# Two-layer graph networks on one core: layer 1 of the second network one pass later, its rows shuffled by DMA and turned by VectorE

### What does this kernel compute?

```python
def layer(h, params):                       # network 1, two layers
    u = jnp.einsum('bid,bjd->bij', h, h) / temper
    a = jax.nn.softmax(u, axis=-1)
    delta = a * adjacency_matrix
    attn = delta / (jnp.sum(delta, axis=-1, keepdims=True) + 1e-10)
    hl, hs, hr = h @ wl.T + b_l, h @ ws.T + b_s, h @ wr.T + b_r
    ctx = (attn * upper) @ hl + diag(attn)[..., None] * hs + (attn * lower) @ hr
    o = (ctx - mean) / jnp.sqrt(var + 1e-12) * g + beta
    return (jax.nn.relu(o), None)
...
x = _layernorm(x + network0(x, adj, ...))
x = _layernorm(x + network1(x, adj, ...))   # x: 128 graphs, 64 nodes, 384 features, float32
```

### What does the change do?

In the second network the passes come in another order: a step does layer 0 of its group 0, layer 1 of group 1 of the step before, layer 0 of its group 1, layer 1 of its group 0. Two other passes, instead of one, now lie between the layers of a group. The second and the next to last pass of the whole network are exceptions (`hurried`): there only one lies between. `head` and `split_t` are gone. In their place sixteen DMAs copy the output of layer 0 from O[0] into XB as 32 x 32 blocks (in a hurried pass eight of them are issued by ScalarE), VectorE turns the blocks into XT, ScalarE applies ReLU to XT in place and copies it to the high half, and GpSimd makes the low half.

```diff
-                    if following(k)[0]:
-                        head(*ahead)
...
+            def shuffle(step, g, it, k):
+
+                if hurried(it, k):
+                    sp.wait_ge(xt_made, (nth(it, k) + 1) * KC)
+                sp.wait_ge(o_ready, step * PAIR + g + 1)
+                for q in range(SHARED if hurried(it, k) else P // BLOCK):
+                    for a in range(P // BLOCK):
+                        sp.dma_start(shuffled[q * BLOCK:(q + 1) * BLOCK, a], piece(a, q)).then_inc(xs_in, 16)
...
+            def step(it, last=False):
+                turned(it, 1)
+                load_xb(it, 1)
+                if not last:
+                    sp.wait_ge(a_free[0], it + 1)
+                    load_a(it + 1, 0)
+                sp.wait_ge(x_free[0], it)
+                load_x(it, 0)
+                store(it - 1, 0)
+
+                shuffle(it, 0, it, 2)
+
+                if not last:
+                    turned(it, 3)
+                    load_xb(it + 1, 0)
...
+                store(it - 1, 1)
+
+                shuffle(it, 1, *((it, 3) if last else (it + 1, 0)))
...
             def split_x(it, k):                      # ScalarE
+                if l:
+                    step, g = group(it, k)
+                    for c in range(KC):
+                        act.wait_ge(xt_made, n * KC + (c + 1))
+                        act.activation(XT[:, c, :], XT[:, c, :], ACT.Relu).then_inc(relu_done, 1)
                 for c in range(KC):
...
+                    act.activation(h[:, 0, c, :], src[c], ACT.Copy).then_inc(ht_hi, 1)
...
+            def split_x(it, k):                      # GpSimd
+                n, h = nth(it, k), HT[half(it, k)]
                 for c in range(KC):
+                    pool.wait_ge(ht_hi, n * KC + (c + 1))
+                    pool.tensor_tensor(h[:, 1, c, :], XT[:, c, :], as_f32(h[:, 0, c, :]), ALU.subtract).then_inc(ht_lo, 1)
...
+            def turn_x(it, k, chunks=range(KC)):
+                step, g = group(it, k)
+                if 0 in chunks:
+                    if layer(k):
+                        dve.wait_ge(xs_in, (step * PAIR + g + 1) * XS_IN)
+                    else:
+                        dve.wait_ge(xb_in, (step * PAIR + g) * XB_IN)
+                    dve.wait_ge(ht_lo, nth(it, k) * KC)
+                for c in chunks:
+                    src = turning[:, c] if layer(k) else loaded[:, c]
+                    dve.transpose(XT[:, c, :], src).then_inc(xt_made, 1)
...
+                    if haste:                        # VectorE, a hurried pass
+                        variance(it, *before)
+                        centre(*before, range(GT))
+                        scale(it, *before, range(GT), ended)
+                    early = on and not opening and not haste
+                    if early:
+                        turn_x(*behind(it, k), range(0, 1))
+                    add_bias(it, k, 0, (UPPER,))
+                    if early:
+                        turn_x(*behind(it, k), range(1, KC))
+                    add_bias(it, k, 0, (LOWER,))
...
                     add_bias(it, k, 2)
                     diagonal(it, k)
+                    if haste:
+                        turn_x(*behind(it, k))
+                    add_bias(it, k, 3)
```

More of the change, by code:

```diff
@@ L814, in network1 @@
     UPPER, LOWER, SELF = range(3)
[L815 to L828, removed]
     BT = 2
@@ L831, in network1, with known, layer, half @@
     SLOTS = 4
+    TILES = [(t, m) for t in range(GT) for m in (UPPER, LOWER, SELF)]
+    JOBS = len(TILES) + GT
+    order = []
+    for k in range(INST):
+        order += [("R", k, tile) for tile in TILES] + [("C", k, t) for t in range(GT)]
+    jobs = Plan(order, order, [], skips=[("C", k, 0) for k in range(PAIR)])
+    def known(it, step):
+        return isinstance(it, int) and it == step
+    def layer(k):
+        return k % LAYERS
+    def half(it, k):
+        if known(it, 0) and k == 0:
+            return 0
+        return 1 if known(it, STEPS) else 1 - layer(k)
+    def rows(it, k):
+        return O[0] if known(it, STEPS) else O[layer(k)]
+    def group(it, k):
+        return (it - 1 if k == 1 else it), (0, 1, 1, 0)[k]
+    def nth(it, k):
+        if known(it, 0):
+            return k - (k > 1)
+        if known(it, STEPS):
+            return LAYERS * GROUPS - 1
+        return it * INST + (k - 1)
+    def behind(it, k):
+        if known(it, 0) and k == 0:
+            return 0, 2
+        if known(it, STEPS - 1) and k == INST - 1:
+            return STEPS, 1
+        return (it + 1, 0) if k == INST - 1 else (it, k + 1)
+    def previous(it, k):
+        if known(it, 0) and k == 2:
+            return 0, 0
+        if known(it, STEPS):
+            return STEPS - 1, INST - 1
+        return (it - 1, INST - 1) if k == 0 else (it, k - 1)
+    def absent(it, k):
+        return JOBS if known(it, 0) and k == 0 or known(it, STEPS - 1) and k == INST - 1 else 0
+    def hurried(it, k):
+        return known(it, 0) and k == 2 or known(it, STEPS - 1) and k == INST - 1
+    STEP_KS, FIRST_KS, LAST_KS = range(INST), (0, 2, 3), (1,)
     ctx = ExitStack()
@@ L891, in network1, with piece @@
         xbg = x.rearrange("(g r i) (c q j) -> g q i c r j", r=GT * P // BLOCK, i=BLOCK, q=P // BLOCK, j=BLOCK)
-        XB_DMAS = P // BLOCK
+        XB_IN, XS_IN = P // BLOCK * 16, (P // BLOCK) ** 2 * 16
+        loaded = XB[:, :, :]
+        shuffled = flat(XB[:, :, :]).rearrange("p (a r j) -> p a r j", a=P // BLOCK, j=BLOCK)
+        SHARED = P // BLOCK // 2
+        def piece(a, q):
+            part = O[0][a * BLOCK:(a + 1) * BLOCK, :, :].rearrange("i t (c q j) -> i (t c) q j", q=P // BLOCK, j=BLOCK)
+            return part[:, :, q]
+        turning = flat(XB[:, :, :]).rearrange("p (a t c j) -> p c t a j", a=P // BLOCK, t=GT, j=BLOCK)
         block = ctx.enter_context(nc.Block())
@@ L925, in _ @@
                 sp.wait_ge(core.stored[g], core.all_stored - g * 16)
+            sp.wait_ge(a_free[0], 1)
+            load_a(1, 0)
             sp.wait_ge(o_out, 1)
[L927 to L946, removed]
+            sp.dma_start(xg[GROUPS - 1], O[1][:, :, :]).then_inc(stored, 16)
+            sp.wait_ge(a_free[1], 1)
+            load_a(1, 1)
+            shuffle(0, 0, 0, 2)
+            turned(0, 3)
+            load_xb(1, 0)
+            shuffle(0, 1, 1, 0)
+            sp.wait_ge(stored, 16)
+            def step(it, last=False):
[11 more added lines that the diff above has]
+                    load_xb(it + 1, 0)
+                    sp.wait_ge(a_free[1], it + 1)
+                    load_a(it + 1, 1)
+                sp.wait_ge(x_free[1], it + 1)
+                load_x(it, 1)
+                store(it - 1, 1)
+                shuffle(it, 1, *((it, 3) if last else (it + 1, 0)))
+            with sp.Fori(1, STEPS - 1, 1) as it:
+                step(it)
+            step(STEPS - 1, last=True)
+            store(STEPS - 1, 0)
+            store(STEPS - 1, 1, O[0])
+            sp.wait_ge(stored, (GROUPS + 1) * 16)
         @block.tensor
@@ L998, in turn, with project, combine @@
                 last.then_inc(et_full, 1)
-            def project(it, l, g, t, which=(UPPER, LOWER, SELF)):
+            def project(it, k, t, which=(UPPER, LOWER, SELF)):
+                l, h = layer(k), HT[half(it, k)]
                 for m in which:
-                    ps = start(("R", l, g, (t, m)), it)
+                    ps = start(("R", k, (t, m)), it)
                     for c in range(KC):
                         for j, (a, b) in enumerate(TERMS):
-                            last = pe.matmul(ps[:, 0:D], lhsT=HT[g][:, a, c, t * P:(t + 1) * P],
+                            last = pe.matmul(ps[:, 0:D], lhsT=h[:, a, c, t * P:(t + 1) * P],
                                              rhs=W[l][m][b][:, c, :], start=(c == 0 and j == 0), stop=(c == KC - 1 and j == 2))
                     last.then_inc(bank_full, 1)
-            def combine(it, l, g, tiles):
-                n = it * INST + (l * PAIR + g)
+            def combine(it, k, tiles):
+                n = nth(it, k)
                 pe.wait_ge(p_lo, n + 2)
                 for t in tiles:
-                    ps = start(("C", l, g, t), it)
+                    ps = start(("C", k, t), it)
                     pe.wait_ge(hl_lo, n * (2 * GT) + (2 * t + 2 + SLOTS))
@@ L1018, in combine, with body @@
                                              start=(side == UPPER and j == 0), stop=(side == LOWER and j == 2))
[L1019 to L1027, removed]
+                    last.then_inc(bank_full, 1 + (absent(it, k) if t == GT - 1 else 0))
+            def body(it, ks):
+                for k in ks:
+                    on = not known(it, STEPS)
+                    project(it, k, 0, (UPPER,))
+                    if known(it, 0) and k == 0:
                         pe.wait_ge(identr_made, 1)
                         pe.wait_ge(cross_made, 1)
-                        scores(0, 0, 0)
```

(246 more changed lines are left out.)

278 lines of the change are left out of this document (79 added, 199 removed).

### Where does the old version spend its time?

One profiled execution on the slowest core, in us unless ns is written; L12 is line 12 of the kernel. 1 busy time (PEld: TensorE's weight loads), 2 busy tenths in 40 slices (PEclk: granted clock), 3 DMA queues, 4 the chain that ended last, 5 costly groups with the idle time before them and its releaser, 6 DMA issues. The chain is left out here.

```text
span 1721.8 us, 31190 instructions
## 1 busy us (share of the span) xinstructions
PE 1680.1 (98%) x9758; PEld 1599.3 (93%) x9758; DVE 1307.8 (76%) x3062; ACT 723.4 (42%) x1654; POOL 933.5 (54%) x965
## 2 busy tenths in 40 slices
PE   9999999999999999999799999999999999999994
PEld 7989989999999999999699999999999999999994
DVE  5676775866767676775678887988888888888877
ACT  4243343334334333343344444544454454454442
POOL 5354454535435344444465756657566665656743
PEclk9999999999999999999899999999999999999997
DMA  8012120211202112120331130311303013130201
GB/s 264 12 62 62 41 83 3 76 43 40 82 3 82 40 58 61 40 62 26 86 82 20 56 62 19 79 18 55 61 25 87 4 55 61 37 79 2 72 1 37
DMA packets 167287, 91.94 MB, mean 53 GB/s; under 512 B 121664, under 2 KB 161088, under 8 KB 167232
## 3 DMA queue, kind: packets, MB, share of 16 engines
q1 hardware_dynamic: 167232, 91.25, 19.1%
HBM read 66.06 MB, written 25.17 MB: 53 GB/s over the span
## 5 line engine op out<-in xcount | busy, mean ns | idle before, releaser
L1005 PE MATMUL core_bank<-core_w,n_ht 128*128 128x384 f32 x3456 | 619.8, 336 | 2.8 <-DVE n_hb L1311 2.8
L1005 PEld LDWEIGHTS core_bank<-core_w,n_ht 128*128 128x128 f32 x3456 | 600.4, 188 | 3.1 <-DVE n_hb L1311 3.1
L331 PE MATMUL core_bank<-n_ht,core_w 128*128 128x512 f32 x1728 | 407.4, 392 | 1.1 <-DVE core_w L611 1.1
L331 PEld LDWEIGHTS core_bank<-n_ht,core_w 128*128 128x128 f32 x1728 | 325.2, 189 | 67.5 <-POOL n_ht L517 1.8
L1190 POOL TENSOR_TENSOR n_hl<-n_hb,n_hl 128x384 fp32r<-128x384 f32 x256 | 271.6, 1083 | 75.1 <-ACT n_hl L1108 75.1
L555 POOL TENSOR_TENSOR n_hl<-n_hb,n_hl 128x384 fp32r<-128x384 f32 x128 | 119.6, 945 | 207.2 <-ACT n_hl L441 207.2
L652 DVE TENSOR_TENSOR n_n<-core_bank,n_n 128x512 fp32r<-128x512 f32 x192 | 131.8, 688 | 113.2 <-ACT n_n L425 111.8
L354 PE MATMUL core_bank<-core_w,n_ht 128*128 128x384 f32 x1152 | 215.4, 337 | 0.0
L1108 ACT ACTIVATE n_hl<-n_hb 128x384 fp32r<-128x384 f32 x256 | 128.2, 521 | 203.7 <-DVE n_hb L1311 201.8
L425 ACT ACTIVATE n_n<-core_bank 128x512 fp32r<-128x512 f32 x192 | 114.3, 596 | 231.7 <-PE core_bank L331 231.7
L354 PEld LDWEIGHTS core_bank<-core_w,n_ht 128*128 128x128 f32 x1152 | 200.0, 188 | 2.5
(11 more groups left out here) (124 smaller groups left out, 2371.5 us busy)
## 6 DMA issues: line engine op xcount, KB each, us to landing
n_f<-in_x_t SPq DMA_DIRECT2D x48, 256.0 KB, 4.1
core_x<-in_x SPq DMA_DIRECT2D x16, 768.0 KB, 4.6
x<-core_o SPq DMA_DIRECT2D x16, 768.0 KB, 3.7
core_x<-x SPq DMA_DIRECT2D x16, 768.0 KB, 4.5
out<-core_o SPq DMA_DIRECT2D x16, 768.0 KB, 3.6
n_xb<-x SPq DMA_DIRECT2D x60, 192.0 KB, 4.0
core_a<-in_adj SPq DMA_DIRECT2D x32, 64.0 KB, 3.0
n_at<-in_adj_t SPq DMA_DIRECT2D x32, 64.0 KB, 3.0
```

Of the source, the lines that this page charges most:

```text
L331: last = pe.matmul(ps[:, :], lhsT=W[l][side][a][:, k, c * P:(c + 1) * P], rhs=HT[g][b][:, k, :], start=(k == 0 and j == 0), stop=(k == KC ...
L1005: last = pe.matmul(ps[:, 0:D], lhsT=HT[g][:, a, c, t * P:(t + 1) * P], rhs=W[l][m][b][:, c, :], start=(c == 0 and j == 0), stop=(c == KC - ...
```

### How long did it take before?

| what | value |
|---|---|
| median of three runs | 1722.0 us (1721.45 to 1723.4) |
| profiled execution, time | 1723.51 us |
| profiled execution, span | 1721.8 us |
| PE busy, whole span | 1680.1 us (98%) |
| DVE busy | 1307.8 us (76%) |
| ACT busy | 723.4 us (42%) |
| POOL busy | 933.5 us (54%) |
| share of PE in the chain that ended last | 38% |
| high part of XT on ScalarE (L1071), one | 621 ns |
| low part of a turned block on VectorE (L1291), one | 685 ns |

### What was predicted before the run?

The prediction took TensorE to bound the second network: 1722.0 us less 21.0 us of removed transposes plus 10.5 us for two hurried passes gives 1711.5 us, between 1703 and 1726.

### What happened to the run time?

Change in run time: +1.0%.

The changed kernel took 1736.8 us (median of five runs, 1736.36 to 1746.38) against 1722.0 us before (also the median of five, 1721.45 to 1723.4): the ratio is 1.0104, with a 95% interval of 1.0074 to 1.0134. It is slower by about 15 us where 1711.5 us were forecast.

A forecast was written before the change was run, and what follows sets the result against it.

The forecast's parts named there:

- the two hurried passes: Second and next-to-last passes of the second network: 4 to 7 us added per pass, about 10.5 us in all.
- only TensorE's own stream was to count: Second network: TensorE, busy 99.97 of 100 us, sets the time as long as the other engines keep up.
- VectorE would stay level: Layer-1 work per chunk: VectorE gives up a 685 ns low half and gets a 681 ns transpose instead.
- the forecast gain: Whole kernel: time falls from 1722.0 to 1711.5 us; chance of faster by over 0.2% put at 0.73.
- TensorE sets the time: Ahead of 16 layer-1 passes: twelve transposes of 1.31 us in the chain removed each time, saving 21.0 us.
- In the usual pass nothing waits for the shuffled copy: Usual layer-1 passes: copy has over 10 us to land, moving 768 KB takes about 5 us; no wait.
- The rival: Sixteen layer-1 passes: slow DMA issue makes VectorE starve TensorE 2 us each, about 1740 us; slower by over 0.2%: 0.15.

### Why was the prediction wrong?

The step of the forecast that failed is this: outside the two hurried passes only TensorE's own stream was to count, since VectorE would stay level and keep up, so waits in the other passes were put down at nothing. Five of those passes, each the first after a jump back of the loop, took 30.1 to 31.3 us where 26.0 us are enough, which is 23.0 us in the profiled execution. The main cause is the place of VectorE's loop in its instruction stream, which the forecast did not look at. The change removed instructions ahead of the loop and in it, and the body came to lie across four blocks of 128 instructions instead of three. Each of the five jumps back then loads code by DMA while VectorE stands still for about 3 us where it stood for 0.45 us. With 82 idle instructions put ahead of the loop, so that it begins relative to the blocks where it began before, the changed kernel took 1721.79 us instead of 1736.8; with 40, a number that leaves it across four blocks, it took 1739.41 us; and 40 of them ahead of the old kernel's loop raised that one from 1722.17 us, its median beside it, to 1734.22 us. The Trainium skill, page "Runtime: NRT & Kernel Launch", section "Instruction fetch mechanics", says that a taken branch whose target is outside the current two-page window of 16 KiB blocks forces a DMA fetch before execution can go on. The trace agrees with the stall on the jump (2.9 to 3.1 us); its fetches for VectorE, though, are of 8 KB, and bodies that lie within three of them went without any, while those across four loaded all of it anew.

With the code placed well the forecast gain did not come either: 1721.79 us is what the old kernel takes (1722.17 us). The 21 us saved were spent again, 16.8 us in the two hurried passes, put down at 10.5 us, and some 3 us in others.

Point by point:

- *TensorE sets the time, so taking 16 x 1.31 us of transposes away saves 21.0 us.* The saving was there: the sixteen passes of 27.0 us fell to the 25.6 us of the others.
- *In the usual pass nothing waits for the shuffled copy.* This held nearly: with the code placed well TensorE was busy 499.02 of 500 us between 1090 and 1590 us. Among the fourteen usual passes of layer 1 VectorE stood for the blocks twice, 0.9 us near the network's beginning and 0.2 us near its end.
- *VectorE stays level, since a transpose of 681 ns replaces a low half of 685 ns.* The exchange was level (a transpose took 690 ns), VectorE was not. It was busy 463.0 of 500 us with the code placed well, and 424.4 us before. The scaling rose from 797 to 1261 ns, about 36 of these 39 us by an estimate from some 79 scalings, because it now runs beside GpSimd's added low halves, which rose from 1294 to 1605 ns. No run takes the two apart, but the single operations do. With nothing on GpSimd beside it one scaling took 603 ns (12 of them, old kernel) and 615 ns (4, changed kernel with the code placed well); beside the split of projections 825 ns on average in the old kernel; beside a low half alone 1409 ns (46, changed kernel). The Trainium skill, page "GPSIMD Engine Reference", section "Specifications", says that GpSimd shares its SBUF interfaces with VectorE and contends with VectorE instructions that have two SBUF inputs. The scaling is one, since it reads O and beta from SBUF, and the trace agrees.
- *How that met the gap.* The transposes moved into the passes that already carry the residual and the statistics. VectorE is busy 27.0 us in each of these, against 25.6 us of TensorE, and 20.7 us in the ones between; in the old kernel it was busy 22.6 us in the pass after a jump and 23.5 us in the fullest. So the changed kernel passes the gap on whole. With 40 idle instructions, at two jumps at which the granted clock stayed at 1.00, the gap was 2.6 and 2.7 us longer than with the code placed well, and so was the pass. In the old kernel a gap longer by 2.5 to 2.7 us cost 1.8 to 2.0 us. The rest of the 4.1 to 5.3 us per jump in the changed kernel's profiled execution is clock: behind the wait the granted clock fell to 0.82 and 0.71, at another jump to 0.50 and 0.56, and eighteen matmuls that take 3.39 us at full clock took up to 5.55 us.
- *The two hurried passes cost 4 to 7 us each, 10.5 us together, because the input of the next pass comes 27 to 30 us into the pass and TensorE wants it after about 22.* The mechanism was right and the size too small: they cost 7.0 and 10.5 us in the changed kernel, 17.5 us, and 16.8 us with the code placed well. The waits were not what was undersized. The input came 22.5 and 25.0 us into the pass, TensorE wanted it after 19.4 and 20.4 us, and in the second it had stood 0.8 us for a bank. What was undersized is what follows the wait: from the first scores to the next pass it took 11.7 and 12.1 us instead of 8.0 us, and in it the granted clock was 0.50 (910 to 915 us and 1664 to 1668 us). The DMAs had their part in both, the waits and what follows. One took about 0.65 us of its engine's time to issue, eight on ScalarE held up its own splits by 5.7 us, and in the second hurried pass VectorE stood 2.5 us waiting for the last block (2.9 us in the changed kernel). Without the shuffles in these two passes the time was 7.8 us less, and the clock did not fall.
- *The rival: the small DMAs issue so slowly that VectorE starves TensorE in every layer-1 pass, about 1740 us.* The number came near, the reason was another: sixteen issues took 10.7 us in a usual pass and landed in time.

The sum with what was measured: 1722 - 21.0 + 16.8 (the hurried passes with the code placed well) = 1717.8 us. Some 2 us come from longer passes after a jump and at the loop's entry, and 1.0 us from the opening pass (28.1 us instead of 27.1). That gives 1720.8 us; 1721.79 us were measured, so about 1 us is not accounted for, less than the ten executions differ (1718.32 to 1723.16 us). The badly placed code adds 15 us to that, which gives the 1736.8 us.

What stays open: why the granted clock falls for longer at one jump than at the next. It is what tells the executions of the changed kernel apart: the three between 1736.36 and 1736.8 us had a mean granted clock of 0.981 or 0.982, the two of 1744.61 and 1746.38 us one of 0.978 and 0.977. No run isolates it. Nor was the number of blocks varied beyond three and four: in the second network the body lay within three blocks at one place (the old kernel, and the changed one with 82 idle instructions) and across four at three places. That three blocks are the limit is an inference from these and from the first network's loop, which fits in three and fetched nothing.

### What carries over to other kernels?

A loop on an engine has a place as well as a length: after any change to an engine's instruction count, compare the instruction fetches and the gap at each jump back, for a "same work, other order" change can pay or gain several microseconds per turn for it (1.8 to 5.3 us here). A gap put down to "issue" at a jump, with a fetch inside it, was code loading here; a few idle instructions ahead of the loop show it, and may cure it. And how much of such a gap reaches the slowest engine depends on the other's fullest pass, not on its mean: with VectorE busy 22.6 us of 25.9 us in the pass after a jump, 1.8 to 2.0 of some 2.6 us got through; with 27.0 us of work there, all of it did.

### What was not expected of the hardware?

- A jump back cost VectorE 0.44 us with the code at hand and 2.9 to 3.2 us with it fetched. The fetches were 8 KB each, 128 instructions apart, 22 in 500 us.
- The same gap cost TensorE 2.6 and 2.7 us per jump where its granted clock stayed at 1.00, and up to 5.3 us where it fell to 0.50 for a while behind the wait.
- A DMA of 48 KB in 128-byte pieces took 0.62 us of its engine's queue to issue (median; 0.59 to 1.69 us), and one of 192 KB 0.85 us (0.59 to 2.25 us): in one stretch of the changed kernel sixteen small ones cost 10.7 us of issue, and four larger ones, for the same bytes, 3.9 us.
- The same scaling on VectorE took 603 or 615 ns with nothing on GpSimd beside it, 797 ns on average before, and 1261 to 1290 ns with GpSimd's low halves beside it.
